# Second attention of a fused two-layer decoder: a new table of steps, and mask and zeros added to the scores by one product per bank instead of three

## The chip, the cores and the metric

One NeuronCore of a Trainium2 chip runs the whole program as one launch. Its engines each take their instructions in order from a queue of their own: PE (TensorE, products), DVE (VectorE), ACT (ScalarE), POOL (GpSimd) and SP (SyncE, which issues the DMAs). They wait for one another through semaphores. The metric is the device time of one execution in microseconds (us).

## The reference

A decoder of two layers on x of 4 x 256 x 256 (4 batches, 256 tokens, 256 channels). The stage that the change touches is the attention of the second layer, 16 heads of width 16:

```python
def _L1_attn_ref(hidden_states, Wq, Wk, Wv, Wb, bb, Wo):
    q = (hidden_states @ Wq).reshape(B, T, H, D)      # likewise k, v
    beta = hidden_states @ Wb + bb
    q, k = _rope(q, k)
    s = jnp.einsum('bihd,bjhd->bhij', k, k) * scale
    s = jnp.where(idx[:, None] > idx[None, :], s, -jnp.inf)
    p = softmax(s)                                    # rows without entry: 0
    A = p * beta[..., None] + jnp.eye(T)
    u = jax.scipy.linalg.solve_triangular(A, v, lower=True)
    sc = jnp.einsum('bihd,bjhd->bhij', q, k) * scale
    sc = jnp.where(idx[:, None] >= idx[None, :], sc, -jnp.inf)
    o = jnp.einsum('bhij,bjhd->bihd', jax.nn.softmax(sc), u).reshape(B, T, HID)
    return o @ Wo
```

x gets this added. Before it stand the first layer and a layer norm, behind it a cross attention and a layer of 64 experts, which the change leaves alone.

## The kernel before

`attention1` (line 1072) has a first part (projections, rotation, line 1184 on) and a main part, the block at line 1355. The main part works on **pairs** of heads: 16 pairs a batch, of which the first 8 (kind KK) are key against key and the other 8 (QK) query against key; 64 pairs in all. It is written by hand as a loop over **steps** (`for step in range(LAST)`, once for each engine), and in step s each engine does its part for pair s and, besides, what the tables of lines 1319 to 1328 put there. A table's number is counted from the first step of a batch (`due`, `events`), so number 24 of batch 0 falls in step 24, where pair 8 of batch 1 is worked on. Here "place n" is step 16b+n.

What stands in a step, in the order of each engine's queue:

- PE: `project` (the product with Wo, line 1525) if due, first of all; `scores` (line 1411): for each of two PSUM banks the products of the pair, then one product of 384 columns that adds zeros (line 1426, `nothing` broadcast) and two of 128 columns that add the causal mask (line 1429, `mask`) through an identity; `solve_rest` (lines 1469, 1475); `turn_e` (line 1441: six transposes of the previous pair's exponentials); `solve_block` (line 1495); `attend` (line 1512); `turn_den` (1521); `turn_s` (1455).
- DVE: `out_u` (line 1726: four copies that bring the solved rows out of PSUM); `maxima` (line 1614, two reductions of the pair); `right_side` (lines 1713, 1716); then `turn_blocks` (1637, a transpose of 128 x 1024), `bring_s` (1644, 1645), `scale_blocks` (1653), the inversion of the triangular blocks (`invert`, lines 1684, 1685, dealt by the table REST), `turn_inverse` (1660), `invert_den` (1733, 1737), `weigh_o` (1747), `add` (1752) and `factors` (1620 to 1627).
- ACT: `exps` (line 1568: exponentials of the pair, which need both maxima), then `out_e` (line 1591: two copies of the previous pair's transposes).
- POOL: `diagonal` (line 1371, the diagonal blocks of the KK pairs) and, for batches 0 to 2, the inversion of the half blocks (`invert_diagonal`, lines 1346 to 1353), which ends with the semaphore `d_done`. For batch 3 DVE does that chain (`invert_halves`, places 12 to 15).

**The solve.** A triangular system of 8 block rows is solved one row a step (table SOLVE, places 24 to 31): `solve_rest` needs the u of the row before (semaphore `u_out`), `right_side` its result and `solve_block` the right side. Batch 3's rows lie behind the last pair, in steps 72 to 79, each in two parts. Then come `attend` (places 32, 33), `weigh_o` (36), `project` and `add` (37). The scores of a pair need the exponentials of two pairs before (the banks are used in turn), and the e tile is reused the same way.

## Time and profile before

| | us |
|---|---|
| median of 3 runs | 1028.21 (1027.62 to 1029.23) |
| the profiled execution | 1026.9 |
| its span, first to last instruction | 1025.1 |
| PE busy in it | 803.8 |
| DVE busy | 649.8 |
| ACT busy | 415.4 |
| POOL busy | 316.7 |
| main part of the second attention | from 514.8 to 807.1 |

Times in the rows are counted from the start of the span. The main part is some 292 us of it. The start of a step can be read off the first of the two reductions of line 1614: there are 64 such pairs. A row "[1.24 <-PE ps L1429]" says that the engine sat idle 1.24 us before it and what released it.

### The profile page before, as it was taken

How to read it: one execution, taken by the hardware profiler on the slowest of the kernel's cores; microseconds unless marked ns; L12 is line 12 of the kernel's file. 1: busy time of each engine (PE TensorE's matmuls, PEld its weight loads, DVE VectorE, ACT ScalarE, POOL GpSimd, SP SyncE). 2: the span in 40 equal slices, each digit the busy share in tenths (PEclk: the TensorE clock that was granted, in tenths of full speed). 3: DMA queues.
4: the chain of work that ended last, by engine and by line, in shares of the span. 5: the costliest groups of instructions: out<-in, count | busy, mean ns of one | idle time of the engine just before them, and what ended most of it. 6: DMA issues, size and time to landing. Idle time of an engine off the chain costs nothing. (4 is left out here: it accounts for less than half of the span.)

```text
span 1025.1 us, 20336 instructions
## 1 busy us (share of the span) xinstructions
PE 803.8 (78%) x6966; PEld 561.4 (55%) x6979; DVE 649.8 (63%) x1621; ACT 415.4 (41%) x1146; POOL 316.7 (31%) x535
## 2 busy tenths in 40 slices
PE   7899533799999999981877697795874326999996
PEld 4799423466666666651755475574653214555553
DVE  3468577453535444414635976877888594888887
ACT  2433131233333333331379766575520053444443
POOL 0200100344445444433445734264000000444441
PEclk9999765799999999995989968798665656999998
DMA  4000072166565643223592506000000201344441
GB/s 155 6 2 1 15 253 96 32 156 177 135 151 108 154 104 48 49 32 90 79 168 50 66 3 94 2 3 1 3 2 2 98 16 62 108 123 126 131 127 41
DMA packets 65114, 78.66 MB, mean 77 GB/s; under 512 B 20838, under 2 KB 54758, under 8 KB 64774
## 3 DMA queue, kind: packets, MB, share of 16 engines
q1 hardware_dynamic: 56006, 64.83, 24.3%
q0 software_dynamic: 9024, 12.71, 7.2%
q8 instruction: 52, 0.85, 0.3%
q14 instruction: 32, 0.26, 0.1%
HBM read 57.66 MB, written 11.74 MB: 68 GB/s over the span
## 5 line engine op out<-in xcount | busy, mean ns | idle before, releaser
L873 PE MATMUL ps<-e_w,e_xgt 128*128 x376 | 159.8, 549 | 1.4 <-ACT e_xgt L924 1.4
L1568 ACT ACTIVATE a_e<-ps,a_nmax 128x128 f32<-128x128 f32 (+1 forms) x256 | 104.3, 420 | 79.6 <-DVE a_nmax L1614 79.4
L1888 POOL TENSOR_TENSOR e_wb<-e_staged,one 128x768 bf16<-128x768 f32 x44 | 64.6, 1467 | 132.4 <-PE ps L1980 132.4
L822 POOL DMA_INDIRECT e_total<-e_y,e_ids x47 | 75.6, 1608 | 77.3 <-DMA e_total<-e_y,e_ids 41.3
L1614 DVE TENSOR_REDUCE a_nmax<-ps 128x2 f32<-128x256 f32 (+1 forms) x128 | 65.3, 553 | 52.1 <-PE ps L1429 50.7
L1441 PE MATMUL ps<-ident,a_e 128*128 128x128 f32 x384 | 65.9, 318 | 36.7 <-ACT a_et L1591 35.5
L1027 DVE COPY e_id_back<-ps 128x2 f32<-128x2 f32 x47 | 7.5, 159 | 136.2 <-PE ps L852 136.2
L873 PEld LDWEIGHTS ps<-e_w,e_xgt 128*128 128x128 f32 x376 | 68.8, 193 | 41.0 <-issue 38.7
L894 PE MATMUL ps<-e_w,e_ht 128*128 x376 | 89.5, 381 | 1.3 <-ACT e_ht L933 0.8
L814 POOL DMA_INDIRECT e_xg<-e_rows,e_ids x47 | 49.1, 1044 | 132.2 <-DVE e_ids L1030 129.1
L2027 ACT ACTIVATE e_sg<-ps 128x512 bf16<-128x512 f32 x96 | 57.3, 597 | 76.7 <-PE ps L1997 65.5
L1371 POOL COPY a_dg<-a_e 32x64 f32<-32x64 f32 x256 | 62.0, 268 | 56.4 <-ACT a_e L1568 43.7
L267 PE MATMUL ps<-ident,xn 128*128 128x128 f32 x80 | 17.4, 396 | 75.0 <-DVE xn L249 72.5
L2053 DVE TENSOR_TENSOR e_sw<-ps,e_sg 128x512 f32<-128x512 f32 x96 | 66.2, 690 | 15.0 <-ACT e_sg L2027 11.6
L894 PEld LDWEIGHTS ps<-e_w,e_ht 128*128 128x128 f32 x376 | 67.8, 190 | 10.4 <-issue 3.1
L1441 PEld LDWEIGHTS ps<-ident,a_e 128*128 128x128 f32 x384 | 49.2, 162 | 43.1 <-ACT a_e L1568 41.0
L2059 DVE TENSOR_TENSOR e_h<-ps,e_sw 128x512 bf16<-128x512 f32 x96 | 66.3, 691 | 7.6
L1980 PE MATMUL ps<-e_wb,e_h 128*128 128x256 bf16 x392 | 58.6, 273 | 1.1 <-DVE e_h L2059 1.1
L2005 PE MATMUL ps<-e_xb,e_wb 128*128 128x512 bf16 x192 | 57.2, 380 | 2.0 <-DVE e_sw L2053 1.8
L1019 DVE SCALAR_TENSOR_TENSOR e_hits<-e_lanes,e_place 128x1024 f16<-128x1024 f32 x47 | 57.2, 1218 | 0.2
L267 PEld LDWEIGHTS ps<-ident,xn 128*128 128x128 f32 x80 | 14.4, 206 | 78.1 <-DVE xn L249 75.1
L1591 ACT ACTIVATE a_et<-ps 128x384 f32<-128x384 f32 x128 | 56.6, 506 | 0.8 <-PE ps L1441 0.7
(273 smaller groups left out, 1658.8 us busy)
## 6 DMA issues: line engine op xcount, KB each, us to landing
e_staged<-in_e_w SPq DMA_DIRECT2D x48, 384.0 KB, 3.0
a_lt<-a_et SPq DMA_DIRECT2D x54, 128.0 KB, 5.6
e_w<-in_e_gate SPq DMA_DIRECT2D x16, 384.0 KB, 3.6
e_w<-in_e_up SPq DMA_DIRECT2D x16, 384.0 KB, 4.9
e_w<-in_e_down SPq DMA_DIRECT2D x16, 384.0 KB, 5.2
a_lt<-a_dqk SPq DMA_DIRECT2D x18, 128.0 KB, 5.3
x<-in_x SPq DMA_DIRECT2D x1, 1024.0 KB, 8.7
e_w<-in_e_gate SPq DMA_DIRECT2D x16, 64.0 KB, 3.5
```

Source lines behind the costliest of these rows:

```text
L822: pool.indirect_dma_start(out=tables.total[:, :], out_offset=bass.IndirectOffsetOnAxis(ap=ids[:, b:b + 1], axis=0), in_=y[:, b % 2, :], in ...
L873: last = pe.matmul(k.ps[:, 2 * (b % 2) + m, 0:H0], xgt[:, b % 2, c, :], w[:, bass.ds(expert_of[b] % W0RING, 1), at:at + H0].rearrange("p a ...
L894: last = pe.matmul(k.ps[:, 4, 0:C], ht[:, b % 2, q, :], w[:, bass.ds(expert_of[b] % W0RING, 1), at:at + C].rearrange("p a n -> p (a n)"), ...
L1371: pool.tensor_copy(dg[quarter(head), q, first:first + 2, t, :], e[BLOCK * q:BLOCK * (q + 1), at % 2, :, col:col + BLOCK])\
L1441: last = pe.transpose(k.ps[:, 4 + i, g * P:(g + 1) * P], e[:, at % 2, i, g * P:(g + 1) * P], k.ident[:])
L1568: last = act.activation(e[:, at % 2, i, cols], bank[:, cols], ACT.Exp, bias=nmax[:, kind, head + i, t:t + 1], accum_out=den[:, kind, b % 2 ...
L1614: dve.tensor_reduce(nmax[:, kind, head:head + 2, t], pair[:, :, cols], AX.X, ALU.max, negate=True)\
L1888: pool.tensor_tensor(self.w[:, j, :], self.staged[:, j, :], self.k.one[:].broadcast_to([P, WCOLS]), ALU.mult)\
L1980: last = pe.matmul(k.ps[:, 4 + t // 2, (t % 2) * C:(t % 2 + 1) * C], h[hj][:, t * P:(t + 1) * P], w[:, j, 2 * C:3 * C], start=False, stop= ...
L2027: act.activation(sg[:, half, :], k.ps[:, (3 * n) % 4, :], ACT.Silu).then_inc(silu_done, 1)
L2053: dve.tensor_tensor(sw[:, half, :], k.ps[:, (3 * n + 1) % 4, :], sg[:, half, :], ALU.mult)\
L2059: dve.tensor_tensor(h[j % 2][:, tok], k.ps[:, (3 * n + 2) % 4, :], sw[:, half, :], ALU.mult)\
```

## The change

- `scores`: the three products a bank that added zeros and mask (640 columns) become one of 384 columns from a tile `far`, which holds both. POOL fills the two `far` tiles while the projections are made ready.
- `out_u`: DVE makes two of the four copies (g = 0, 1), ACT the other two (g = 2, 3), with a semaphore `u_out_act` of their own, for which PE waits wherever it waits for `u_out`. On ACT they are the first thing in the step after the row.
- POOL makes the half blocks of batch 3 too; `invert_halves` on DVE is gone.
- `turn_blocks` goes in two halves, at places 10 and 11; `bring_s` and `scale_blocks` move from 11 to 12.
- `turn_inverse` moves from 23 to 24, the solve from 24..31 to 25..32, `attend` from 32, 33 to 33, 34.
- `weigh_o` moves from 36 to 35 and stands ahead of the inversion in DVE's step; `project` is cut into its two token tiles, at places 36 and 37, each last in PE's step instead of first; `add` moves from 37 to 38.

The core of the diff:

```diff
-        FACTORS, TURN_S, TURN_BLOCKS, S_IN, SCALE_BLOCKS = 9, 10, 10, 11, 11
-        HALVES = {12: range(0, 4), 13: range(4, 8), 14: range(8, 12), 15: range(12, 15)}
+        FACTORS, TURN_S, TURN_BLOCKS, S_IN, SCALE_BLOCKS = 9, 10, (10, 11), 12, 12
...
-        TURN_INVERSE = 23
-        SOLVE = {24 + s: s for s in range(BLOCKS1)}
+        TURN_INVERSE = 24
+        SOLVE = {25 + s: s for s in range(BLOCKS1)}
...
-        ATTEND = {32: FOURS[0:2], 33: FOURS[2:4]}
-        INVERT_DEN, TURN_DEN, OUT_DEN, WEIGH_O, PROJECT, ADD = 32, 33, 34, 36, 37, 37
+        ATTEND = {33: FOURS[0:2], 34: FOURS[2:4]}
+        INVERT_DEN, TURN_DEN, OUT_DEN, WEIGH_O, PROJECT, ADD = 32, 33, 34, 35, (36, 37), 38
...
-                    if b == B - 1:
-                        continue
                     pool.wait_ge(scaled, b + 1)
...
-                        bank = k.ps[:, 2 * (at % 2) + i, :]
-                        pe.matmul(bank[:, 0:E1COLS], identb[:], nothing[:].broadcast_to([P, E1COLS]), start=False, stop=False,
-                                  skip_group_check=True)
-                        for col in (0, 2 * P):
-                            last = pe.matmul(bank[:, col:col + P], identb[:], mask[kind][:], start=False, stop=True,
-                                             skip_group_check=True)
+                        last = pe.matmul(k.ps[:, 2 * (at % 2) + i, 0:E1COLS], identb[:], far[kind][:], start=False, stop=True,
+                                         skip_group_check=True)
...
                     pe.wait_ge(u_out, solved(b, s, part))
+                    pe.wait_ge(u_out_act, solved(b, s, part))
...
                 for step in range(LAST):
                     rows = events(step, SOLVE)
-                    if due(step, PROJECT) >= 0:
-                        project(due(step, PROJECT))
...
+                    for t in range(TPB):
+                        if due(step, PROJECT[t]) >= 0:
+                            project(due(step, PROJECT[t]), t)
...
+                def out_u(b, s, part):
+                    t, q = s // 4, s % 4
+                    rows = slice(BLOCK * q, BLOCK * (q + 1))
+                    act.wait_ge(u_product, solved(b, s + 1, part))
+                    some = slice(places(b, part)[0] // 2, (places(b, part)[-1] + 1) // 2)
+                    for g in range(2, 4):
+                        to = u[rows, t, :, :].rearrange("p (a g) (z d) -> p g a z d", g=4, d=HD)[:, g, some, 0:4:3, :]
+                        last = act.activation(to, k.ps[BLOCK * g:BLOCK * (g + 1), bank_of(part),
+                                                       256 + 2 * some.start * HD:256 + 2 * some.stop * HD]
+                                              .rearrange("p (a z d) -> p a z d", z=2, d=HD), ACT.Copy)
+                    last.then_inc(u_out_act, done_by(b))
+
+                act.wait_ge(u_zeroed, 1)
                 for step in range(LAST):
+                    for b, row in events(step - 1, SOLVE):
+                        for part in parts(b):
+                            out_u(b, row, part)
```

How it moves instructions, at three places. In these lists L1529 and L1527 are the product with Wo, L1441 and L1436 the transposes of `turn_e`, a_lt the pair's products, L1614 and L1630 the maxima.

PE before, batch 0's product with Wo between step 36 and the scores of step 37:

```order
L1441 MATMUL ps<-ident,a_e 128x128 x6
L1529 MATMUL ps<-a_wo,a_ot 128x256 x4
L1420 MATMUL ps<-a_lt 128x128
L1422 MATMUL ps<-a_lt 128x256
L1420 MATMUL ps<-a_lt 128x128
L1422 MATMUL ps<-a_lt 128x256
L1426 MATMUL ps<-a_nothing,a_identb 128x384
L1429 MATMUL ps<-a_mask,a_identb 128x128 x2
L1426 MATMUL ps<-a_nothing,a_identb 128x384
L1429 MATMUL ps<-a_mask,a_identb 128x128 x2
L1441 MATMUL ps<-ident,a_e 128x128 x6
```

PE with the change, from the end of step 36 to the end of step 37:

```order
L1436 MATMUL ps<-ident,a_e 128x128 x6
L1527 MATMUL ps<-a_wo,a_ot 128x256 x2
L1419 MATMUL ps<-a_lt 128x128
L1421 MATMUL ps<-a_lt 128x256
L1419 MATMUL ps<-a_lt 128x128
L1421 MATMUL ps<-a_lt 128x256
L1424 MATMUL ps<-a_far,a_identb 128x384 x2
L1436 MATMUL ps<-ident,a_e 128x128 x6
L1527 MATMUL ps<-a_wo,a_ot 128x256 x2
```

The product is no longer one lump ahead of the next pair's scores; half of it follows each of two steps, and the six small products of zeros and mask are now two.

DVE before, steps 36 and 37 (L1684 and L1685 the inversion, L1747 `weigh_o`, L1752 `add`):

```order
L1614 TENSOR_REDUCE a_nmax<-ps 128x2 x2
L1684 TENSOR_TENSOR a_prod<-a_prod,a_inv 128x576
L1685 TENSOR_REDUCE a_inv<-a_prod 128x16x6
L1747 TENSOR_TENSOR a_ot<-ps,a_ot 128x512
L1614 TENSOR_REDUCE a_nmax<-ps 128x2 x2
L1684 TENSOR_TENSOR a_prod<-a_prod,a_inv 128x640
L1685 TENSOR_REDUCE a_inv<-a_prod 128x16x4
L1752 TENSOR_TENSOR x<-ps,x 128x512
```

DVE with the change, step 35 and the start of step 36:

```order
L1630 TENSOR_REDUCE a_nmax<-ps 128x2 x2
L1754 TENSOR_TENSOR a_ot<-ps,a_ot 128x512
L1702 TENSOR_TENSOR a_prod<-a_inv,a_blk 128x480
L1703 TENSOR_REDUCE a_prod<-a_prod 128x48
L1702 TENSOR_TENSOR a_prod<-a_inv,a_blk 128x448
L1703 TENSOR_REDUCE a_prod<-a_prod 128x64
L1630 TENSOR_REDUCE a_nmax<-ps 128x2 x2
```

`weigh_o`, which the product with Wo waits for, comes one step earlier and ahead of that step's inversion.

ACT before, one step of the solve:

```order
L1568 ACTIVATE a_e,a_den<-ps,a_nmax 128x128
L1568 ACTIVATE a_e,a_den<-ps,a_nmax 128x256
L1568 ACTIVATE a_e,a_den<-ps,a_nmax 128x128
L1568 ACTIVATE a_e,a_den<-ps,a_nmax 128x256
L1591 ACTIVATE a_et<-ps 128x384 x2
```

ACT with the change, the same:

```order
L1601 ACTIVATE a_u<-ps 32x2x2x16 x2
L1568 ACTIVATE a_e,a_den<-ps,a_nmax 128x128
L1568 ACTIVATE a_e,a_den<-ps,a_nmax 128x256
L1568 ACTIVATE a_e,a_den<-ps,a_nmax 128x128
L1568 ACTIVATE a_e,a_den<-ps,a_nmax 128x256
L1591 ACTIVATE a_et<-ps 128x384 x2
```

Two copies of the solved row now stand on ACT between the copies of one pair and the exponentials of the next.

## Rows read from the trace of the kernel before

**Rows 1.** Timeline of DVE: maxima of steps 16, 32, 47, 48 and 63 (start, duration)

```profile
560.30 1.02 DVE L1614 TENSOR_REDUCE a_nmax<-ps 128x2 f32<-128x256 f32 x2 [1.38 <-PE ps L1429]
...
618.09 1.02 DVE L1614 TENSOR_REDUCE a_nmax<-ps 128x2 f32<-128x256 f32 x2
...
679.83 1.02 DVE L1614 TENSOR_REDUCE a_nmax<-ps 128x2 f32<-128x256 f32 x2 [0.63 <-PE ps L1429]
...
683.05 1.02 DVE L1614 TENSOR_REDUCE a_nmax<-ps 128x2 f32<-128x256 f32 x2
...
750.69 1.02 DVE L1614 TENSOR_REDUCE a_nmax<-ps 128x2 f32<-128x256 f32 x2
```

**Rows 2.** Timeline of DVE: maxima of steps 4 and 6

```profile
528.66 1.02 DVE L1614 TENSOR_REDUCE a_nmax<-ps 128x2 f32<-128x256 f32 x2 [1.78 <-PE ps L1429]
...
533.92 1.02 DVE L1614 TENSOR_REDUCE a_nmax<-ps 128x2 f32<-128x256 f32 x2 [1.77 <-PE ps L1429]
```

**Rows 3.** Timeline of ACT: first exponential of step 6

```profile
534.98 0.37 ACT L1568 ACTIVATE a_e<-ps,a_nmax 128x128 f32<-128x128 f32 x1 [0.31 <-DVE a_nmax L1614]
```

**Rows 4.** Timeline of PE and of DVE where batch 0 is projected (steps 36, 37)

```profile
635.99 3.78 PE L1529 MATMUL ps<-a_wo,a_ot 128*128 128x256 f32 x8 [3.11 <-DVE a_ot L1747]
...
641.39 1.02 DVE L1614 TENSOR_REDUCE a_nmax<-ps 128x2 f32<-128x256 f32 x2 [5.45 <-PE ps L1429]
```

**Rows 5.** Timeline of PE: the same product for batch 3

```profile
804.35 1.99 PE L1529 MATMUL ps<-a_wo,a_ot 128*128 128x256 f32 x8 [1.41 <-DVE a_ot L1747]
```

**Rows 6.** Timeline of PE in step 30: one bank's mask products, the next bank's zeros

```profile
610.84 0.28 PE L1429 MATMUL ps<-a_mask,a_identb 128*128 128x128 bf16 x2
610.95 0.33 PE L1426 MATMUL ps<-a_nothing,a_identb 128*128 128x384 bf16 x1
```

**Rows 7.** Busy time by stretch: PE, PEld, DVE, ACT, POOL; granted clock, DMA share, GB/s

```profile
627.00:634.00 7.00, 2.87 (x24) 1.99 (x22) 6.72 (x13) 5.06 (x21) 3.78 (x16) 1.00 0.76 100
641.00:654.00 13.00, 6.89 (x67) 4.84 (x68) 12.40 (x15) 7.45 (x30) 6.08 (x24) 1.00 0.00 1
655.00:668.00 13.00, 12.60 (x236) 9.36 (x234) 9.37 (x29) 8.00 (x35) 0.00 (x0) 0.50 0.01 3
```

**Rows 8.** Timeline of DVE in step 39: turn_inverse

```profile
651.64 2.22 DVE L1660 STREAM_TRANSPOSE a_xtri<-a_inv 128x1024 f32<-128x1024 f32 x1
```

**Rows 9.** Timeline of DVE: maxima of steps 45, 46, and between them out_u

```profile
673.13 1.02 DVE L1614 TENSOR_REDUCE a_nmax<-ps 128x2 f32<-128x256 f32 x2
...
675.18 0.92 DVE L1726 COPY a_u<-ps 32x64 f32<-32x64 f32 x4 [0.57 <-PE ps L1495]
676.22 1.02 DVE L1614 TENSOR_REDUCE a_nmax<-ps 128x2 f32<-128x256 f32 x2
```

**Rows 10.** Timeline of ACT in step 47: first exponential, then the copies of out_e

```profile
680.89 0.37 ACT L1568 ACTIVATE a_e<-ps,a_nmax 128x128 f32<-128x128 f32 x1 [1.13 <-DVE a_nmax L1614]
...
682.49 0.88 ACT L1591 ACTIVATE a_et<-ps 128x384 f32<-128x384 f32 x2
```

**Rows 11.** Timeline of PE in step 47: turn_e, solve_block

```profile
680.39 0.87 PE L1441 MATMUL ps<-ident,a_e 128*128 128x128 f32 x6
681.49 0.44 PE L1495 MATMUL ps<-a_rhs,a_xtri 32*32 32x16 f32 x32 [0.23 <-DVE a_rhs L1716]
```

**Rows 12.** Groups by line and shape, ACT: the smallest copy out of PSUM (busy, mean ns)

```profile
L1241 ACT ACTIVATE a_beta<-ps 128x16 f32<-128x16 f32 x8 | 1.4, 178 | 0.0
```

**Rows 13.** Timeline of POOL: first and last instruction of batch 0's half blocks

```profile
549.93 1.53 POOL L1346 TENSOR_TENSOR a_inv<-a_eye,a_blk 128x512 f32<-128x512 f32 x1 [8.87 <-DVE a_blk L1653]
...
563.64 0.26 POOL L1353 TENSOR_TENSOR a_inv<-a_inv,a_d_prod 128x28 f32<-128x28 f32 x1
```

**Rows 14.** Timeline of DVE behind the last pair: add, first and last out_u of batch 3

```profile
769.25 0.69 DVE L1752 TENSOR_TENSOR x<-ps,x 128x512 f32<-128x512 f32 x1 [1.91 <-PE ps L1529]
...
777.18 1.59 DVE L1726 COPY a_u<-ps 32x32 f32<-32x32 f32 x8 [0.53 <-PE ps L1495]
...
796.19 1.63 DVE L1726 COPY a_u<-ps 32x32 f32<-32x32 f32 x8
```

80 lines of the change are left out of this document (37 added, 43 removed).

## The prediction

> **What bounds the kernel now.** I read the table of busy times first: no engine is busy throughout the second attention, so its time is made by loops between engines, and they have to be read step by step. The starts of the maxima give the length of each batch's 16 steps [rows 1]: 618.09 - 560.30 = 57.8 us with batch 1's pairs, 683.05 - 618.09 = 65.0 with batch 2's, and 750.69 - 683.05 = 67.6 for only 15 steps of batch 3's (batch 2's first 15 took 679.83 - 618.09 = 61.7). Then I read what ends the idle time in each kind of step:
>
> - Steps 0 to 15: two steps take 5.26 us [rows 2]. ACT is nearly full (0.31 us idle in two steps [rows 3]), the rest of the loop is transposes, next scores, maxima.
> - Places 1 to 7: DVE carries the inversion; in 641:654 it is busy 12.40 of 13 us, PE 6.89 [rows 7].
> - Place 5, in two batches: PE begins with the product with Wo, which waits 3.11 us for `weigh_o`, queued behind the inversion, and takes 3.78; the pair's scores are behind it and DVE waits 5.45 us [rows 4].
> - Solve rows: at the low clock (0.50 in 655:668) PE is busy 12.60 of 13 us [rows 7]; at the high clock the chain product, `out_u`, maxima, right side, product makes 3.09 us a step [rows 9].
>
> **The change part by part**, each as a difference to the profiled span of 1025.1 us.
>
> *Zeros and mask in one product.* Two products of 128 columns per bank go. At the high clock the next product starts 610.95 - 610.84 = 0.11 us after them [rows 6], so 0.22 us a step, twice that at the low clock. In steps 0 to 15 the scores stand once in each loop of two steps, and ACT has 0.31 us of slack for it: 7.5 x 0.22 = **-1.6 us**. In DVE's steps it is worth nothing. The greater fill of `far` on POOL lies beside projections and weights; I cost it at nothing, and at 1 us if that cover were gone.
>
> *POOL and batch 0.* POOL's chain of half blocks takes 549.93 to 563.90, 14.0 us [rows 13]. It starts when `scale_blocks` is done and ends where DVE wants it, at place 17: the maxima of step 16 are at 560.30 [rows 1], those of step 17 one step of 2.6 or 2.9 later, and the inversion behind them. `scale_blocks` now comes one step later, about 2.6 us [rows 2], and nothing else in these steps grows. So DVE waits at place 17: **+2.6 us**, once. In later batches the steps between are of 3.1 us [rows 9] or more, and the chain just fits. Bounds: 0 and 3.5.
>
> *`turn_inverse` one step later.* Its 2.22 us [rows 8] stand today in a step that DVE fills anyway; at place 24 the step has no inversion and DVE needs about 3.2 us of it. Three batches: 3 x -2.1 = **-6.3 us**, since the row that it delays is moved too.
>
> *The product with Wo.* With `weigh_o` a step earlier and ahead of the inversion, the product's operand is there long before it, and the scores no longer stand behind it: 5.45 us [rows 4], twice: **-10.9 us**. What is late next is PE itself. Half a product is 1.0 us at the high clock [rows 5] and 1.9 at the low [rows 4]. PE has in such a step 6.89/13 x 3.5 = 1.9 us of other work, 1.7 without the mask, and about 3.2 at the low clock. At the high clock 1.7 + 1.0 hides beside DVE's 3 us; at the low one 3.2 + 1.9 = 5.1 stands out by 2. Today the clock falls just there, after a stretch in which PE was busy 2.87 of 7 us [rows 7]. Place 3, which DVE now fills for 4.2 us, is again such a stretch, so I take 1.2 for each half: 2 batches x 2.4 = **+4.8 us** (bounds 0 and 8).
>
> *Half blocks of batch 3 on POOL.* They stand on DVE between solve rows and make 15 steps 67.6 instead of 61.7 us [rows 1]. POOL has nothing else there, and 14 us [rows 13] fit between places 12 and 17: **-5.9 us**.
>
> *The solve rows.* DVE's four copies (0.92 us [rows 9]) become two. ACT gets two of 64 elements: its smallest copy, 16 elements, takes 178 ns [rows 12], one of 384 takes 0.44 [rows 10], between them 0.21; 0.43 for two. A page puts a price on it too: the Trainium skill, ScalarE: Activation LUTs, "What ACT_TABLE_LOAD costs", gives 186 ns + 0.833 ns an element with 93 ns of overlap, an estimate of 0.39 us for the pair, which would change the sum by nothing. The price is not the point, the place is. ACT's exponentials take 682.49 - 680.89 = 1.60 us and its copies 0.88 [rows 10], and `out_u_act` is queued behind both, while all of PE's next `solve_rest`, `turn_e` (0.87) and `solve_block` (0.44 [rows 11]) wait for it. From the end of a row's product: scores and maxima 2.05, ACT 2.48, its copies 0.43, then 0.15 of wait and 0.4 + 0.8 + 0.4 on PE: 6.7 us for two steps, some 3.4 each against 3.09. (The 2.05 is the 3.09 of a step less right side, product and 0.22 of mask; `solve_rest` is taken like `solve_block`.) So at the high clock a row gets 0.28 us slower (some four a batch), at the low clock, where PE is full [rows 7], 0.44 faster (some three or four). The halves of `turn_blocks` now fit in the idle time of DVE. Together 3 x -0.4 = **-1.2 us** (bounds -3 each, all high and ACT not the limit, and +3, all low).
>
> *Behind the last pair.* One more solve row lies behind it, without scores: +2.3. DVE no longer waits for the product with Wo (1.91 [rows 14]) but a little for `attend` (+0.5): +0.9. The eight rows of batch 3 take 19.0 us for seven [rows 14], of which 1.6 a row are the eight copies; four go to an idle ACT, and the loop through PE becomes the bound, 0.43 less a row: -3.4. `turn_den` and ACT's copy now lie beside the second half of `attend`: -0.8. Together **-3.3 us**.
>
> Sum: -1.6 + 2.6 - 6.3 - 10.9 + 4.8 - 5.9 - 1.2 - 3.3 = **-21.8 us**. Span 1025.1 - 21.8 = 1003.3; the execution had 1.8 us around its span, so 1005.1 for one like it. The median of the runs is 1.3 us above the profiled one: 1028.2 - 21.8 = **1006.4 us**.
>
> **The rivals.**
>
> *Low clock in all solve rows.* Rows 7 show 1.00 held with PE busy 53% (641:654) and lost after 41% (627:634). In the DVE steps PE now has 1.7 us of 3.3, 51%, nearer to where it fell. If each batch enters the solve low and stays there, a row costs PE its 0.9 + 0.4 + 0.8 + 0.4 = 2.5 us times 1.9, the ratio of rows 4 and 5, less what ACT's wait hides: 4.2 to 4.6 instead of 3.4, for some three more rows in three batches: +10 us, **1016**. The Trainium skill, TensorE: Matmul & The Clock Gate, "The HAM clock gate", says that half rate is the default and activity releases it; by that rule taking products away works against this change, and the rows at 0.50 agree. Chance 0.20.
>
> *The whole stage at the low clock, slower than before.* The same mechanism from step 0, where PE keeps 1.7 us of 2.5, 67%. If that were too little, the loop of two steps would take on 0.7 us of transposes and 0.6 of scores (0.87 and 0.9 us at half the clock), 3.15 us a step instead of 2.63: +7 for 15 steps. With each solve row at 4.2 to 4.7 and each half product at 1.9 us, batch 1's steps are at +5 against today, batch 2's at +4, batch 3's at -3, what lies behind at -2: **+11**, and the median at **1039**. It decides once the clock of steps 4 to 15 falls. Against it: 1.00 was held at 53%. Chance 0.03.
>
> *ACT does not pace the solve and the clock stays high.* If ACT reaches its copies in time, a row takes 2.9 us (3.09 less the mask), and the product halves hide wholly: -0.45 x 18 - 4.8 = -13 more: **993**. For it: the removed stall is what lets PE idle. Against: ACT's queue is in order. Chance 0.14.
>
> *The change doesn't do what it says at the Wo product:* the wait moves, `weigh_o` itself waiting for `attend` (place 34) or its denominators, with DVE's inversion behind it. If 3 us of each 5.45 stay and POOL's wait comes in every batch (3 x 2.6), it is +11: **1018**. PE finishes `attend` before the scores of step 35, for which DVE waits anyway. Chance 0.06.
>
> **How the numbers follow.** Forecast 1006.4 with chance 0.55, its own bounds 999 to 1012; rivals 0.20, 0.03, 0.14, 0.06; 0.02 for none of these. The range 996 to 1017 takes in the forecast, the low-clock rows and the nearer part of the fast rival. A measurement of this kernel tells 0.2% (2 us) from no change. Faster by more than that: all but the slow-stage rival and half of the unknown, 0.95; within: 0.02; slower: 0.03.
>
> **What would show it.** Right: the maxima of step 37 without a wait of over 2 us; DVE waiting for POOL 2 to 3 us at step 17, and only there; step 39 at about 3.5 us, without the transpose; solve steps of 3.3 to 3.5 at the high clock, with PE's `solve_rest` released by ACT; 15 steps of batch 3's pairs in 55 to 57 us; the eight last rows in some 18 us. Wrong: `solve_rest` released by DVE throughout, a granted clock of 0.50 in steps 4 to 15 or in all solve rows, or a new wait of DVE ahead of `weigh_o`.

## The result, and the profile after

The changed kernel took **1021.0 us** (median of 20 runs, 1010.6 to 1028.7), the kernel before in the same rounds 1027.6 us (20 runs, 1024.4 to 1030.5). The medians are 6.5 us or 0.64% apart. The ratio is **0.9922 [0.9898, 0.9946]**; it leaves out the three slowest of the 20, which lie over 1.5% above the fastest, so it flatters the change a little. The forecast was 1006.4 us with a range down from 1017, so the sign was right and two thirds of the gain never came.

The profiled execution of after is the fastest of its 20: 1010.6 us, span 1008.8, 16.3 us less than before's 1025.1. It shows the mechanisms but flatters the sum; 1.5 of the 16.3 us lie ahead of step 0 (its maxima start at 515.59 for 517.06). The other 10 us have to be found in the other runs, and the only thing recorded of those is their mean granted clock. Here it is for both; the clocks of before are those of 79 further runs, made beside the experiments below:

| | runs | mean granted clock | us |
|---|---|---|---|
| before, beside the experiments | 79 | 0.852 to 0.870 | 1024.5 to 1036.6 |
| after, three of its runs | | 0.845, 0.831, 0.816 | 1010.6, 1019.2, 1028.7 |
| after, all | 20 | 0.813 to 0.848 | 1010.6 to 1028.7 |

Over after's 20 runs time and clock go together with a correlation of -0.93; 0.01 of clock goes with 4.8 us. TensorE ran at a lower clock in every run of after than in any of those 79.

Where the clock went can be read in the busy times of stretches. Columns: from:to, length, then busy us (instructions) of PE, PEld, DVE, ACT, POOL, then granted clock, DMA share, GB/s. The stretches are steps 3 to 15, 16 to 31, 32 to 47, 48 to 62, and what lies behind the last pair. First before:

```profile
525.86:560.30 34.44, 25.49 (x240) 17.96 (x240) 17.02 (x35) 32.02 (x131) 18.61 (x69) 1.00 0.47 96
560.30:618.09 57.79, 44.97 (x866) 33.31 (x867) 46.96 (x106) 40.67 (x164) 32.80 (x102) 0.85 0.35 46
618.09:683.05 64.96, 50.98 (x940) 36.75 (x938) 48.60 (x110) 39.80 (x161) 27.12 (x93) 0.84 0.23 33
683.05:750.69 67.64, 52.46 (x828) 37.91 (x828) 53.32 (x126) 38.02 (x152) 15.68 (x65) 0.74 0.01 2
750.69:807.07 56.38, 33.07 (x836) 23.86 (x836) 42.40 (x135) 4.66 (x14) 0.00 (x0) 0.61 0.01 2
```

Then the same stretches of after; their boundaries are also its answer to [rows 1]:

```profile
525.87:561.26 35.39, 26.79 (x188) 17.18 (x188) 17.31 (x36) 31.05 (x128) 16.62 (x64) 0.85 0.37 84
561.26:622.10 60.84, 48.15 (x712) 31.98 (x716) 42.77 (x86) 44.01 (x180) 33.68 (x107) 0.66 0.34 46
622.10:680.78 58.68, 49.18 (x876) 33.80 (x876) 45.24 (x96) 43.07 (x175) 25.32 (x88) 0.77 0.21 34
680.78:736.73 55.95, 46.19 (x776) 31.28 (x780) 43.32 (x90) 41.20 (x168) 25.95 (x88) 0.76 0.01 2
736.73:790.78 54.05, 33.93 (x932) 25.29 (x932) 35.39 (x99) 11.58 (x50) 3.92 (x11) 0.61 0.01 3
```

In the first stretch PE executes 188 matmuls where it had 240, and is busy longer, 26.8 against 25.5 us: the clock is 0.85, it was 1.00. In the second it is 0.66 for 0.85.

Set beside the terms of the forecast, with steps 0 to 2 taken in (all times from maxima to maxima; e4 is a second profiled execution of after, below):

| steps | before | after | difference | forecast | e4 |
|---|---|---|---|---|---|
| 0 to 15 | 43.24 | 45.67 | +2.4 | -1.6 | 51.34 |
| 16 to 31 | 57.79 | 60.84 | +3.0 | +0.1 | 59.13 |
| 32 to 47 | 64.96 | 58.68 | -6.3 | -5.6 | 58.67 |
| 48 to 62 | 67.64 | 55.95 | -11.7 | -11.4 | 54.93 |
| behind the last pair | 55.69 | 53.36 | -2.3 | -3.3 | 54.34 |
| sum | 289.32 | 274.50 | -14.8 | -21.8 | 278.41 |

In after the last three lines hold within 1 us and the first two are off by 4.0 and 2.9. In e4 the first is off by 9.7, the others by 0.7 to 2.0.

What answers [rows 4], the product with Wo. Timeline of PE and DVE of after (start, us, engine line, operation, idle before and who ended it):

```profile
636.84 1.03 PE L1527 MATMUL ps<-a_wo,a_ot 128*128 128x256 f32 x4
...
640.00 1.02 DVE L1630 TENSOR_REDUCE a_nmax<-ps 128x2 f32<-128x256 f32 x2
```

The half product has no wait, is short (1.03 us, the high clock), and the maxima wait for nothing where they waited 5.45 us. Steps 36 and 52 went from 9.04 and 8.99 us to 2.91 and 2.92.

Two waits are new. Timeline of DVE of after at step 17, then of ACT before the first exponential, in before and in after:

```profile
567.28 1.00 DVE L1702 TENSOR_TENSOR a_prod<-a_inv,a_blk 128x768 f32<-128x768 f32 x1 [2.04 <-POOL a_inv L1354]
```
```profile
514.79 1.28 ACT L1568 ACT_TABLE_LOAD   x1 [1.19 <-PEq L1184]
518.12 0.37 ACT L1568 ACTIVATE a_e<-ps,a_nmax 128x128 f32<-128x128 f32 x1 [2.05 <-DVE a_nmax L1614]
```
```profile
516.98 1.28 ACT L1568 ACT_TABLE_LOAD   x1 [4.42 <-DVE a_nmax L1630]
518.27 0.37 ACT L1568 ACTIVATE a_e<-ps,a_nmax 128x128 f32<-128x128 f32 x1
```

The first is the wait for POOL that the forecast had. The second it had not. The load of the exponential's table used to run under the wait for the first maxima; now it stands behind that wait, and step 1 takes 6.11 us for 4.48. The only new thing ahead of it on ACT is `act.wait_ge(u_zeroed, 1)`. The Trainium skill, ScalarE: Activation LUTs, "What ACT_TABLE_LOAD costs", gives 1283 ns for the load, as the rows have, and a drain of about 1380 ns beside it; of that these rows show nothing behind the load, since the exponential starts 1.29 us after the load's start.

The solve rows of after are mostly at the low clock, and there they are as forecast. Timeline of PE and DVE of after in step 42, to be read with the third line of [rows 7]:

```profile
661.11 0.82 PE L1424 MATMUL ps<-a_far,a_identb 128*128 128x384 bf16 x2
661.87 0.63 PE L1471 MATMUL ps<-a_u,a_et 64*32 64x16 f32 x32
662.42 1.54 PE L1436 MATMUL ps<-ident,a_e 128*128 128x128 f32 x6
...
661.97 1.02 DVE L1630 TENSOR_REDUCE a_nmax<-ps 128x2 f32<-128x256 f32 x2 [1.55 <-PE ps L1424]
```

PE goes from one product to the next without a gap, and DVE waits 1.55 us for it. Step 43 takes 4.08 us; its counterpart of before at the low clock throughout (step 27) took 4.50.

### The profile page after: what moved, and what is told of

Same layout as the page of the kernel before. It is cut to its first block and busy times, and to the rows that moved or that the text cites. A ratio compares the mean times of both kernels' runs of the same rounds, so it can differ in the third digit from the quotient of the medians.

```text
span 1008.8 us, 19887 instructions
## 1 busy us (share of the span) xinstructions
PE 799.5 (79%) x6723; PEld 549.0 (54%) x6723; DVE 626.2 (62%) x1516; ACT 431.3 (43%) x1226; POOL 331.5 (33%) x565
## 5 line engine op out<-in xcount | busy, mean ns | idle before, releaser
L1436 PE MATMUL ps<-ident,a_e 128*128 128x128 f32 x384 | 76.0, 353 | 38.5 <-ACT a_et L1591 35.4
L1630 DVE TENSOR_REDUCE a_nmax<-ps 128x2 f32<-128x256 f32 (+1 forms) x128 | 65.3, 552 | 50.1 <-PE ps L1424 49.7
L1436 PEld LDWEIGHTS ps<-ident,a_e 128*128 128x128 f32 x384 | 57.3, 181 | 56.1 <-ACT a_e L1568 54.1
L814 POOL DMA_INDIRECT e_xg<-e_rows,e_ids x47 | 52.8, 1123 | 106.2 <-DVE e_ids L1030 101.3
L2058 DVE TENSOR_TENSOR e_sw<-ps,e_sg 128x512 f32<-128x512 f32 x96 | 66.3, 690 | 14.9 <-ACT e_sg L2032 11.6
L1985 PE MATMUL ps<-e_wb,e_h 128*128 128x256 bf16 x392 | 58.7, 273 | 1.1 <-DVE e_h L2064 1.1
L933 ACT ACTIVATE e_ht<-ps 128x512 f32<-128x512 f32 x47 | 28.1, 597 | 68.5 <-PE ps L885 68.5
```

The lines of the kernel that those rows point to most:

```text
L1436: last = pe.transpose(k.ps[:, 4 + i, g * P:(g + 1) * P], e[:, at % 2, i, g * P:(g + 1) * P], k.ident[:])
L1630: dve.tensor_reduce(nmax[:, kind, head:head + 2, t], pair[:, :, cols], AX.X, ALU.max, negate=True)\
L1985: last = pe.matmul(k.ps[:, 4 + t // 2, (t % 2) * C:(t % 2 + 1) * C], h[hj][:, t * P:(t + 1) * P], w[:, j, 2 * C:3 * C], start=False, stop= ...
L2058: dve.tensor_tensor(sw[:, half, :], k.ps[:, (3 * n + 1) % 4, :], sg[:, half, :], ALU.mult)\
```

## Experiments

The two profiles left three theories. **A**: the product taken away is itself what cost, because TensorE then loses its clock. **B**: the new queue order on ACT paces the solve (the forecast's own step, perhaps too small). **C**: the two small waits. All kernels below were timed beside the kernel before; ratios are to it.

### One edit at a time

**e1: the product in three again**, all else as changed.

```
-  last = pe.matmul(k.ps[...][0:E1COLS], identb[:], far[kind][:], start=False, stop=True)
+  pe.matmul(bank[:, 0:E1COLS], identb[:], <zero column of far, broadcast to 384>, ...)
+  for col in (0, 2 * P):
+      last = pe.matmul(bank[:, col:col + P], identb[:], far[kind][:, 0:P], ...)
```

> The changed kernel with zeros and mask added by three products a bank again (zeros of 384 columns, mask of 128 twice); the new table of steps, the copies on ACT and the rest of the change stay. Clock theory: the smaller products took from PE the work that held its clock, so with them back the granted clock of steps 0 to 15 returns to 0.9 or more, the runs lie within 6 us of one another as those of the kernel before did, and the median is 16 to 22 us below it, some 1006 to 1011. Rival (the table of steps is what falls short, the single product helps by its 0.2 to 0.4 us a step): 1 to 4 us slower than the changed kernel, some 1022 to 1025, and the spread stays.

1015.6 us (6 runs, 1012.9 to 1021.2), ratio 0.9887 [0.9863, 0.9912], clocks 0.863 to 0.874. Giving the columns back makes the kernel 5.4 us *faster* than the 20 runs of the change, and 10.9 us faster than the 12 of e4 on the same chip. The clock came back as expected, the time only in part: 16 to 22 us under before were expected and 12.8 came, and the runs still spread over 8 us. The product also has a gain that e1 gives up: steps 32 to 47 take 62.8 us in e1 and 58.7 in both profiles of the change, in part since in rows that are at the low clock either way the 256 columns a bank cost their time (step 43, at 0.50 in all three: 4.50 us against 4.08).

**e2: the one product alone**, on the kernel before.

> The kernel before with only the single product of 384 columns a bank; no other part of the change. Clock theory: slower than before by 4 to 12 us, a spread of more than 10 us between runs, clock of steps 0 to 15 below 0.85. Rival: 1 to 4 us faster than before, since each step's scores are 0.2 to 0.4 us shorter, and no more spread.

1031.9 us (12 runs), ratio **1.0035 [1.0013, 1.0058]**: slower than before, with clocks of 0.813 to 0.836 where before had 0.854 to 0.867. By the medians it is 3.5 us, just under the 4 to 12 that were expected. In its profiled execution steps 3 to 15 lose nothing (34.61 us for 34.44), and steps 16 to 31 are the worst, at a clock of 0.57 where before has 0.85:

```profile
527.16:561.77 34.61, 23.87 (x188) 15.12 (x188) 16.97 (x35) 31.89 (x133) 18.21 (x68) 0.95 0.46 97
561.77:623.36 61.59, 54.32 (x802) 36.58 (x803) 47.11 (x106) 40.61 (x164) 33.28 (x103) 0.57 0.33 44
```

**e4: the changed kernel again**, for a second trace.

> The changed kernel as it is, on this chip and with its own profile. Clock theory: the spread of 18 us is in the kernel, not in a chip: again over 10 us, median 1017 to 1024, and a profile of another execution shows its extra time in stretches at the low clock, in steps 0 to 15 and in the solve rows. Rival: the spread came from other chips, and here the runs lie within 5 us.

1026.5 us (12 runs, 1013.8 to 1028.0), ratio 0.9963 [0.9934, 0.9991], clocks 0.812 to 0.846; profiled span 1016.2. The median is 2.5 us above what was expected, and the spread of 14 us on one chip shows that it is in the kernel. Steps 3 to 15 of e4, then of e1, which differs from it by the columns alone:

```profile
529.29:570.36 41.07, 37.22 (x188) 22.81 (x188) 17.35 (x35) 32.25 (x132) 18.39 (x68) 0.54 0.33 76
```
```profile
529.18:563.51 34.33, 25.45 (x240) 17.96 (x240) 17.33 (x35) 30.74 (x128) 16.51 (x64) 1.00 0.35 83
```

Same work of DVE and ACT, 22% fewer matmuls, and 6.7 us longer. Two steps take 6.3 us there, as the rival "whole stage at the low clock" had worked out (2 x 3.15).

**f2: is it the number of products or the columns?** The changed kernel with a zeros product of 256 columns added ahead of the one of 384: two products and 640 columns a bank, as many columns as the three.

> The changed kernel with its one product of 384 columns and, ahead of it, one of zeros of 256 columns in each bank: as many columns as the three products had, in two instructions. Clock theory by work of PE: as e1_three_products, granted clock 0.86 to 0.875, median 1013 to 1017, spread under 9 us. Rival (the layout of the three products or their number mattered, not the columns): as the changed kernel, 1021 to 1027 with a spread over 10 us.

1014.9 us (6 runs), ratio 0.9894 [0.986, 0.9927], clocks 0.857 to 0.875: e1 again, with two products for its three. It is the columns, not the number.

**e3: all four copies of `out_u` on DVE**, all else as changed.

> The changed kernel with all four copies of out_u on DVE and no semaphore from ACT. If ACT's queue paces the solve rows as forecast, a row at the high clock goes from about 3.4 to about 3.1 us and the 24 rows beside pairs gain 3 to 6 us, while batch 3's eight rows behind the pairs lose 3 us: together within 3 us of the changed kernel. Rival (the copies on ACT cost nothing beside pairs): only the loss behind the pairs, 3 to 5 us slower. The spread between runs stays by either.

1020.7 us (6 runs), ratio 0.9926 [0.9909, 0.9943]: not told apart from the change. Behind the last pair it takes 59.97 us for 53.36, so the copies on ACT are worth up to 6.6 us there (its clock is low for some 50 us behind the last pair, after's for 42); ahead of it nothing can be concluded, since its clock was low for 165 of the 230 us. B needed a kernel with a steady clock.

**k1 and k2: the kind of columns.** After all other kernels it was still open why 1.00 was held with PE busy 53% in [rows 7] and lost in steps 3 to 15 of after, where it is busy 76%. In steps 3 to 15 of after, about half of PE's busy time, 13.8 of 26.8 us, is transposes (`turn_e`). k1 gives the changed kernel time of PE back as one more transpose ahead of each bank's scores, k2 the same operands as a product; the scores overwrite both.

```
+  pe.transpose(bank[:, 0:P], k.ident[:], k.ident[:])                           # k1
+  pe.matmul(bank[:, 0:P], k.ident[:], k.ident[:], start=True, stop=True, ...)  # k2
```

> The changed kernel with one more f32 transpose of 128 columns (identity by identity, mode transpose) ahead of each bank's scores, which overwrite it. TensorE's other transposes, six a step, take 0.87 us at the high clock, 0.145 us each, so each bank gets about as much of TensorE's time as the zeros product of 256 columns in f2 gave (0.11 us). Theory T (transposes do not hold the clock, products do; the Trainium skill, TensorE: Matmul & The Clock Gate, Part 4: PE-mode transpose, says that transposes do not count as busy in the same way, and here 13.8 us of the change's busy time in steps 3 to 15 are transposes): the clock stays where the change has it, 0.81 to 0.85, with times of 1020 to 1035 us, since the transposes only lengthen the loops. Rival (any time of TensorE counts): clock 0.857 to 0.875 and 1012 to 1021 us, as f2.

> The same as k1 with the same operands, but as an ordinary f32 product in place of a transpose. By theory T the clock goes back up to f2's (0.857 or more); the time then hangs on what an f32 product costs, which no row of these traces shows for this shape: at the transpose's 0.145 us it is f2's 1012 to 1020 us, at four times that the scores come 0.9 us later in each step of the loops that TensorE closes, up to +25 us on the change. By the rival k1 and k2 have the same clock for the same busy time.

k1: **1087.7 us** (5 runs, 1084.0 to 1089.5), ratio 1.0575 [1.0555, 1.0596]. k2: 1058.9 us (6 runs, 1036.9 to 1097.1; too scattered for an interval). Busy times of steps 3 to 15, k1 and then k2:

```profile
535.64:589.68 54.04, 54.04 (x216) 37.43 (x215) 17.34 (x36) 32.26 (x130) 20.32 (x72) 0.50 0.23 53
```
```profile
532.92:572.88 39.96, 36.97 (x240) 25.57 (x238) 17.38 (x35) 31.47 (x129) 16.38 (x60) 0.98 0.19 52
```

In k1 PE is busy without a gap for 54 us, half as long again as the whole stretch took before, and stays at 0.50 throughout (4.10 us a step). In k2, where the same operands go through as products (two instructions each in the trace, 0.39 to 0.49 us together), the clock is 0.98 and a step takes 3.05 us. In these steps, then, busy time doesn't hold the clock; products do, and transposes don't. The Trainium skill, TensorE: Matmul & The Clock Gate, "Part 4: PE-mode transpose", says that a transpose "doesn't count as PE-busy the same way"; these two rows agree.

Neither expectation foresaw k1's size: its clock (0.792 to 0.797) is under the 0.81 to 0.85 of the theory, and its time 53 us over the upper end. And the finding has a limit. In steps 26 to 29, solve rows, k2 too is at 0.51, with PE busy 25.60 of 26.10 us, after 1.00 in steps 4 to 25; e1 is at 1.00 there. What decides the clock in the solve these two kernels don't show.

### The waits mended

**f1: e1 with both waits taken away.** ACT's wait for `u_zeroed` is moved into its first `out_u`, and batch 0's `turn_blocks`, `bring_s` and `scale_blocks` are back at steps 10 and 11.

```
-  act.wait_ge(u_zeroed, 1)            # ahead of the loop
+      if b == 0 and s == 0:
+          act.wait_ge(u_zeroed, 1)    # in out_u
-  if due(step, SCALE_BLOCKS) >= 0:
+  if due(step, SCALE_BLOCKS) >= 1 or step == 11:
```

> Three products a bank (as e1_three_products) and two waits of the changed kernel mended: ACT's wait for the zeroed u stands ahead of its first copy of a solved row instead of ahead of its first exponential, and for batch 0 turn_blocks, bring_s and scale_blocks stay in steps 10 and 11. If the table load of ACT was pushed behind the wait for the first maxima, step 1 goes from 6.1 back to 4.5 us; if POOL's start sets the wait in step 17, that step goes from 4.8 to 2.9 us. Together 3.5 us below e1_three_products, some 1012. Rival for step 1 (the longer step comes from PE or the DMAs): step 1 stays at 6.1.

1011.0 us (6 runs, 1007.2 to 1021.6), ratio 0.986 [0.9819, 0.9902]. Timeline of DVE at step 17 and of ACT at the start:

```profile
566.44 1.02 DVE L1707 TENSOR_TENSOR a_prod<-a_inv,a_blk 128x768 f32<-128x768 f32 x1
```
```profile
517.09 1.28 ACT L1572 ACT_TABLE_LOAD   x1 [1.19 <-PEq L1186]
520.42 0.37 ACT L1572 ACTIVATE a_e<-ps,a_nmax 128x128 f32<-128x128 f32 x1 [2.05 <-DVE a_nmax L1635]
```

Step 1 is back from 6.10 to 4.49 us and step 17 from 4.82 to 2.98: 3.5 us by the steps, 4.6 by the medians (of two chips, with intervals that overlap). C holds, and moving one wait is enough to move the table load.

**f4: the product with Wo as before**, in e1 (one piece, first on PE in its step, `weigh_o` at place 36).

> e1_three_products with weigh_o, the product with Wo and add at their old places (36, 37, 37; weigh_o behind the inversion, the whole product first in PE's step). If the stall was worth what the forecast said, two steps of 9.0 us come back and the kernel is 9 to 12 us slower than e1_three_products, 1025 to 1027. Rival (the stall's time comes back elsewhere, since the clock is lower behind a stretch without it): 3 to 6 us slower, 1019 to 1021.

1023.8 us (12 runs), ratio 0.9975 [0.9945, 1.0005]: 8.2 us over e1, between what the two theories gave (9 to 12, 3 to 6). The old row is back to the hundredth:

```profile
640.96 3.78 PE L1531 MATMUL ps<-a_wo,a_ot 128*128 128x256 f32 x8 [3.11 <-DVE a_ot L1758]
```

### What paces the solve

f1's rows 1 to 4 of batch 0 run at clock 1.00. They alternate: steps 26 to 29 take 4.65, 3.10, 4.12, 3.13 us. Timeline of ACT and PE of f1:

```profile
593.61 0.88 ACT L1595 ACTIVATE a_et<-ps 128x384 f32<-128x384 f32 x2
594.51 0.45 ACT L1607 ACTIVATE a_u<-ps 32x64 f32<-32x64 f32 x2
...
595.10 0.44 PE L1475 MATMUL ps<-a_u,a_et 32*32 32x16 f32 x32 [1.55 <-ACT a_u L1607]
...
599.30 0.37 ACT L1572 ACTIVATE a_e<-ps,a_nmax 128x128 f32<-128x128 f32 x1 [1.36 <-DVE a_nmax L1635]
```

In one row ACT's copies stand behind four exponentials and `out_e`, and PE waits 1.55 us for them; in the next ACT is ahead and waits itself for the maxima. That is B.

**g1: ACT copies only in batch 3**, otherwise f1.

```
-  for g in range(2):                            # DVE
+  for g in range(2 if b == B - 1 else 4):
-  for part in parts(b):                         # ACT
+  for part in parts(b) if b == B - 1 else ():
```

> The kernel with three products and the two mended waits (f1_two_waits_mended, 1011.0 us, span 1009.4), with one edit: ScalarE copies its half of the solution only in batch 3, where no scores are left; in batches 0 to 2 VectorE copies all four blocks of a row, as in the kernel before. Theory (in-order ScalarE paces the rows): where the clock is high, rows of the solve in f1 and f3 alternate between 3.1 and 4.1 us because ScalarE's two copies stand behind an exponential and an eviction; they should all come out at 3.1 to 3.3 us, as rows 3.09 of before, while rows at the low clock should go back from 4.1 to 4.5 us to the 4.5 to 5.0 of before. With some 10 rows at the high clock and 8 at the low one in batches 0 to 2 that is 10 x -0.5 and 8 x +0.4, about -2 us, more if the clock stays high longer. Batch 3's rows and the rest unchanged. Rival (VectorE's own work paces the rows, and the alternation comes from the evictions of the turned blocks): the alternation stays and with two more copies on VectorE (0.45 us for two) each row grows by 0.3 to 0.45 us, +5 to +8 us.

1009.0 us (6 runs), ratio 0.9822 [0.9792, 0.9852], 2.0 us under f1 though the intervals overlap. The alternation is gone: steps 26 to 29 take 3.52, 3.53, 3.96 and 4.20 us, the third with `bring_s` and `scale_blocks` in it, the fourth with the clock falling (0.58). Together that is no less than f1's (15.2 against 15.0 us), and the rows don't come to 3.1 us. Timeline of DVE, one row of g1, gap by gap:

```profile
593.42 1.02 DVE L1636 TENSOR_REDUCE a_nmax<-ps 128x2 f32<-128x256 f32 x2
594.36 0.22 DVE L1726 TENSOR_TENSOR a_rhs<-ps,a_s_rows 128x64 f32<-128x64 f32 x1
594.68 0.23 DVE L1729 TENSOR_TENSOR a_rhs<-a_vq,a_rhs 128x64 f32<-128x64 f32 x1
594.82 1.14 DVE L1661 STREAM_TRANSPOSE a_blk<-a_dg 128x512 f32<-128x512 f32 x1
595.99 0.92 DVE L1739 COPY a_u<-ps 32x64 f32<-32x64 f32 x4
596.94 1.02 DVE L1636 TENSOR_REDUCE a_nmax<-ps 128x2 f32<-128x256 f32 x2
```

DVE is full: 3.52 us is its work, and the 1.14 of it is the half transpose that the change put into each of two rows. [rows 9] had no transpose in it. So the rows were costed too low, whichever engine copies: with ACT 3.75 us on average (loop through ACT's queue), without it 3.52 in the rows that have a half transpose (DVE).

### The clock in the solve

In f1 the solves of batches 1 and 2 begin at the low clock (steps 40 to 45, 56 to 59). Can columns hold it there, as they did in steps 3 to 15?

**f3: filled at places 1, 2, 3, 6, 7, 8**: f1 with two more products of zeros, 384 columns each, ahead of each bank's scores in batches 1 to 3; the scores overwrite them.

```
+  for _ in range(2 if b >= 1 and n in (1, 2, 3, 6, 7, 8) else 0):
+      pe.matmul(bank[:, 0:E1COLS], identb[:], <zeros>, start=True, stop=True)
```

> As f1_two_waits_mended, with extra products of zeros that are overwritten: two of 384 columns in each bank ahead of the pair's own products, in places 1, 2, 3, 6, 7 and 8 of batches 1 to 3, where DVE's inversion sets the step and PE waits. Clock theory: the solve rows begin at the high clock, where a row takes 3.4 instead of 4.1 to 5.0 us; some 20 us at the low clock go in each of batches 2 and 3, and the median is 6 to 14 us below f1, 998 to 1006. Rival (the low clock in the solve rows costs nothing on the whole, or the extra products delay the scores): within 2 us of f1 or slower.

1022.6 us (12 runs), ratio 0.9962 [0.9937, 0.9987], 11.6 us over f1, where 6 to 14 under it were expected, at a clock no lower (0.871 to 0.889, f1 0.857 to 0.878). The low stretches behind step 33 are gone, but the products delay the scores where these are waited for. Timeline of DVE: the maxima of steps 33 and 34 wait for the scores,

```profile
633.95 1.02 DVE L1638 TENSOR_REDUCE a_nmax<-ps 128x2 f32<-128x256 f32 x2 [3.65 <-PE ps L1431]
...
639.48 1.02 DVE L1638 TENSOR_REDUCE a_nmax<-ps 128x2 f32<-128x256 f32 x2 [2.65 <-PE ps L1431]
```

and steps 34 and 37 go from 3.29 and 3.30 to 4.47 us. The steps ahead of places 7 and 8 didn't grow.

**g2: filled only at places 4, 7 and 8**, in f1.

> f1_two_waits_mended with two products of 384 columns of zeros, overwritten by the first score product, ahead of each bank's scores at places 4, 7 and 8 of batches 1 to 3 (f3 had them at places 1, 2, 3, 6, 7 and 8; its steps behind places 7 and 8 were not longer, 3.65 and 3.32 us as in f1, those behind places 1, 2, 3 and 6 were, by 1 to 2 us). Theory (the columns that TensorE is given just ahead of the solve decide its clock in it, and a product in a gap costs nothing): the stretch of steps 40 to 44 and 56 to 59, at the low clock in f1 (30.6 and 13.7 us low in the two batches), goes to the high clock, rows there from 4.1 to 5.0 us to 3.1 to 4.1 us: -4 to -6 us on f1, none of the steps 33 to 39 longer by over 0.3 us. Rival (it takes the whole of f3's columns to hold the clock): the low stretches stay where they are and the time is f1's within 2 us.

1012.2 us (4 runs), ratio 0.986 [0.9837, 0.9883]: f1's time. Steps 40, 41 and 56, 57 are now at the high clock, and of the steps up to 41 only 22 grew by over 0.2 us (3.39 for 3.06), so the products are nearly free there. But the solve row at step 42, the kind in which PE waits for ACT's copies (1.54 us), takes 6.65 us for 5.21 and the one at 58 6.09 for 5.04, and the clock falls in both; it falls again in steps 46 (5.90 for 3.69) and 62 (6.02 for 4.08). The expected -4 to -6 us did not come.

**g3: g1 and g2 together**, and **h1**, the same kernel on another chip.

> The edits of g1 and g2 together. If ScalarE paces rows at the high clock and the filled places give the high clock to batches 2 and 3, nearly all rows of batches 0 to 2 take 3.1 to 3.3 us: 24 rows against f1's mean of about 4.1 is up to -15 us, less the rows with a batch's first row and its turned S (5 us in any kernel) so -8 to -12 us, 999 to 1003 us. If either theory falls the gain is that of the other edit alone (-2 or -5 us); if both fall it is slower than f1 by the 5 to 8 us of the copies.

> g3_both unchanged, beside the two below on one chip. Its profiled execution there was the slowest of its six (1008.4 us at a mean clock of 0.878; the others down to 994.8 us at 0.898), so its trace shows the low clock in rows 4 to 7 of each batch's solve (5.05 us a row against 3.52). Theory: the time goes by which rows are at the low clock; 995 to 1008 us again, 1000 in the middle, and 3.5 us a row wherever the clock is high. Rival: g3's low times belong to that chip, and it is 1009 us (g1 without filling) here.

1000.2 us (ratio 0.9728 [0.9691, 0.9765]) and 1000.9 us (0.9724 [0.9694, 0.9755]), 6 runs each. This is the best version that was seen twice, 20 us under after and 26 to 27 under before. The expected 8 to 12 us on f1 came (10.8, 10.2), where each edit alone brought 2 and nothing. The reading is that with DVE copying no row at the high clock is long, and that with the products the clock is high when the rows begin. g3's trace has it so (1.00 in steps 26 to 28, 42 to 44 and 58 to 60), h1's only in part: steps 42 to 44 and 58 to 60 are at 0.50 there, in an execution of 1002.2 us. So the gain is shown by the medians, its cause is in part argued.

Not all differences between profiled executions lie in this stage either. From the last `add` to the end of the span the traces fall into two groups: 218.7 to 218.8 us (before, after, e1, e4, f1, k1, k2) and 215.1 to 215.9 (all others, e2, g3 and h1 among them), in which the clock rises earlier behind the stage. What decides it wasn't found, and in the medians it can't be told apart.

The price of a row at each clock, busy times by stretch of g3, steps 26 and 27, then 30 and 31:

```profile
591.71:598.75 7.04, 5.92 (x192) 4.42 (x192) 6.63 (x19) 5.84 (x24) 0.00 (x0) 1.00 0.01 2
607.08:617.18 10.10, 10.10 (x232) 7.71 (x236) 5.04 (x16) 4.96 (x20) 7.22 (x19) 0.50 0.35 62
```

At 1.00 DVE is the fuller (6.63 of 7.04), at 0.50 PE is busy 10.10 of 10.10 us: 3.5 against 5.05 us a row. The first two carry a half transpose and the last two none; steps 30 and 31 at 1.00 take 3.10 us each in h2 below, so the low clock costs such a row 1.95 us.

**h2 and h3: products in the solve too**, one for each bank at places 11 to 13, or two at 10 to 14, on top of g3.

> g3_both with one more overwritten product of zeros, 384 columns, ahead of each bank's scores at places 11, 12 and 13 (rows 2 to 4 of the solve). At the high clock VectorE has no gap in a row of g3 (copies 0.93, maxima 1.02, 0.22, 0.23, a half transpose 1.13 us in 3.52 us) while TensorE waits 0.5 to 1.0 us for it twice a row, so two products (0.34 us together) lie in a gap. Theory (columns ahead and inside hold the clock): the low stretch in places 13 to 0 (three rows of 5.05 us and one of 4.93 us in each batch) starts later or goes: each row saved is -1.5 us, up to 12 rows; -4 to -12 us on h1. Rival (the low clock there comes from the long rows themselves, in which TensorE waits whatever it is given): same time as h1, or +1 to +2 us by longer low rows (0.8 us of products a row at the low clock).

> g3_both with two such products for each bank at places 10 to 14. Theory: TensorE's clock is high in all rows but those that a fourfold product (1.3 us at the low clock) has made long; if columns in the rows decide, this has the higher clock of the three and the rows 5 to 7 come to 3.5 to 4 us: -8 to -15 us on h1 less up to 0.3 us a row (24 rows, 7 us) where the four products of 0.17 us don't fit TensorE's gap. Rival: the products delay the scores and with them the maxima; rows of 3.9 to 4.2 us at the high clock and over 5.5 at the low, +5 to +10 us on h1.

h2: 998.3 us (992.0 to 1007.3), ratio 0.9704 [0.9663, 0.9745], not told apart from h1; the 4 to 12 us that were expected did not come. h3: 1014.6 us (1002.9 to 1026.0), ratio 0.9847 [0.979, 0.9904], slower than h1 by 13.7 us, more than the rival's 5 to 10. Its profiled execution, the fastest of the six, is at 1.00 from step 3 to step 62. Busy times, steps 26 to 28, and the timeline of PE and DVE in step 26:

```profile
593.34:606.85 13.51, 12.31 (x295) 8.03 (x297) 10.22 (x30) 7.44 (x30) 1.33 (x1) 1.00 0.01 2
```
```profile
596.47 0.50 PE L1420 MATMUL ps<-a_far,a_identb 128*128 128x384 bf16 x2
...
598.09 1.02 DVE L1639 TENSOR_REDUCE a_nmax<-ps 128x2 f32<-128x256 f32 x2 [1.27 <-PE ps L1431]
```

The clock is held, and rows such as step 27 take 4.38 us for 3.52, because the four products push the scores back and DVE waits 1.27 us for them. Where such rows fall to the low clock after all they are longer still: in h2's steps 42 to 44 (0.50), 6.62, 6.07 and 6.08 us. Columns inside a loop that PE closes cost what they give (h2) or more (h3).

## Why the prediction missed

**One product for three (-1.6 in steps 0 to 15, nothing elsewhere).** This is the step that failed. It took the high clock for given and priced the products by their 0.22 us [rows 6]. The prediction weighed the clock as a rival, gave 0.20 to low solve rows and 0.03 to the stage from step 0, and let "1.00 was held at 53%" [rows 7] speak against the latter; but a busy share with transposes in it is not what the clock goes by (k1). The text also took the rows at 0.50 as bearing the rule out; there PE is busy 12.60 of 13 us [rows 7] and stays low, so by busy time they speak against it. (In the slow-stage rival, 15 steps of 0.52 us are 7.8, where it has 7.) Its sign of being wrong, a granted clock of 0.50 in steps 4 to 15, came nearly to the letter in e4, which is at 0.50 from step 6 to 16. After the change, transposes are half of PE's time in steps 0 to 15, and the products taken away were a quarter of the columns of all its products there (256 of 1024 a bank). e1 and the change differ by the columns alone: +5.4 us by the medians (+10.9 by e4, on one chip), 6.7 us in steps 3 to 15 of e4's profiled execution. On the kernel before, e2, it is +0.35%, and there the loss is in steps 16 to 31 (61.59 us for 57.79), where the forecast had nothing. So the price is +5 at least where -1.6 stood: **7 us of the miss**. The Trainium skill, TensorE: Matmul & The Clock Gate, "The HAM clock gate", has the rule that activity releases the full rate; e1, e2, e4 and f2 bear it out for products, and k1 shows that transposes are not such activity. The text named the rule as a rival and then counted the wrong activity.

**POOL's wait (+2.6).** Right in place and cause; 2.0 us on DVE and 1.8 to 2.2 on step 17. **The table load** was not seen: 1.6 us in step 1. The forecast went through what the new wait does to DVE and PE, and asked of ACT only what `out_u` costs, not what stands between its wait and the first exponential. Both together 3.5 us by the steps, 4.6 by the medians (e1 against f1), against 2.6: **1 to 2 us of the miss**.

**The solve rows (-1.2).** At the low clock right: 4.50 to 4.08. At the high clock the mechanism was right (PE's `solve_rest` released by ACT, in every second row) and the size was not: 3.75 us a row against 3.4 forecast, and 3.1 of before. Two rows of 6.7 us were reckoned with the halves of `turn_blocks` in DVE's idle time; they take 1.14 us each and stand ahead of DVE's own copies. In f1, without the product and the waits, 16.9 us (1027.9 in its rounds) of the forecast's 22.8 came (its sum less those two terms); the **6 us** left lie in steps 16 to 47 (4 us by the steps: steps 32 to 47 of f1 are at the low clock for some 30 us, of before for some 21) and behind the last pair (1.6). How much of it is the size of a row and how much the clock was not separated.

**`turn_inverse` (3 x -2.1), Wo (2 x -5.45, +4.8), batch 3's half blocks (-5.9).** Step 39 went from 5.62 to 3.31 us and 55 from 5.58 to 3.31, but the steps that now hold the transpose took back 0.6 each (40: 3.02 for 2.37, 56: 3.02 for 2.47): -1.7 for the pair of steps where -2.1 stood (-1.0 in batch 0). Steps 36 and 52 went by -6.1 each, more than forecast. The +4.8 for the halves did not come as such: they run at the high clock (1.03 us, lower end of the bounds), but steps 35 and 51 took on the 0.6 us of `weigh_o`, and f4 prices the whole move at 8.2 us where 10.9 - 4.8 = 6.1 was forecast. Steps 57 to 62 took 29.6 us and take 25.2, -4.4 where -5.9 stood; the clock is 0.57 there, before 0.62. So it is luck that steps 48 to 62 as a whole came within 0.3 us of the forecast: misses of both signs cancel.

**Behind the last pair (-3.3).** -2.3. Timeline of DVE of after, first and last `out_u` of batch 3 and the last `add`, to set beside [rows 14]:

```profile
765.14 0.78 DVE L1733 COPY a_u<-ps 32x32 f32<-32x32 f32 x4 [0.54 <-PE ps L1492]
...
781.29 0.80 DVE L1733 COPY a_u<-ps 32x32 f32<-32x32 f32 x4
...
790.09 0.69 DVE L1759 TENSOR_TENSOR x<-ps,x 128x512 f32<-128x512 f32 x1 [2.09 <-PE ps L1527]
```

Seven rows take 16.15 us for 19.01, -2.9 (forecast -3.4). They were to be bound by the loop through PE, and the rows show it: DVE waits 0.2 us a row at first, up to 0.8 later.

**The range.** The median lies 4 us above its upper end, near the times of two rivals (the moved Wo wait 1018, low solve rows 1016), but not for their reasons: the Wo wait is gone, and what is missing is the clock in all of the stage, two small waits and longer rows. What stays open: which steps are low in the runs at 0.82 has no trace, only e4's (0.833) and after's (0.845), and why one execution keeps the clock in a step that another loses was not found; e4's median lies 8.6 us above its profiled execution, and no trace shows where. Nor was it tried whether the small products of the solve (32 by 32) hold the clock as the large ones do.

## What to carry to other kernels

In a stage where TensorE waits part of the time, don't price a removed product by its duration: count the clock's cover in products, leave transposes out, and measure the removal alone (here the other edits gained 12.8 us and this one gave at least 5 back). Products that do nothing can earn their place (g3, h1), but here only where nobody waits for what stands behind them on PE and where the loop they lead into has no long wait of PE. When a wait or a copy is put on another engine, price its place in that engine's queue, and what ran under that engine's first wait until now.
